# A second norm transposed through memory instead of by TensorE and ScalarE, and a first chunk computed in halves

### What is the reference?

```python
# x: (2, 2048, 512)
n = layernorm(x)
f, i_raw, g = n @ Wf, n @ Wi, n @ Wg
i = silu(i_raw) * sigmoid(-f)
o = scan over time of  o_t = sigmoid(f_t) * o_(t-1) + i_t
rms = o * rsqrt(mean(o * o) + 1e-5)
x1 = x + (rms * g_norm_weight * silu(g)) @ Wo
m = layernorm(x1)                                  # the second norm
logits = m @ gate_w.T                              # 8 experts, rank 16
w = the two largest of softmax(logits), normalised, times 16
lora = sum over experts of ((m @ A_e.T) * w_e) @ B_e.T
out = x1 + m @ W.T + lora
```

### What was edited?

In blocks 0 to 6 the second norm's result is written with its columns in another order, VectorE transposes its 32 by 32 squares, the queue of SyncE stores each tile to memory (x2_rows) and loads it back in four strips per half block; ScalarE and VectorE split what has landed. The last block is still transposed by TensorE. For tiles 2 and 3 of block 0, ScalarE computes the statistics from a sum that the residual's instruction leaves, and scales; VectorE only transposes. The order of residuals, statistics and norms at the end of block 0 changes. At the start, piece 1 of the weights is loaded before tiles 2 and 3 of x; VectorE takes the low part of piece 0 and GpSimd that of piece 1; TensorE computes the three projections of chunk 0 for the first 256 tokens around the transposes of tiles 2 and 3, then for the last 256.

```diff
     NSQ = P // SQ
-    MOVES = 2 * NSQ * NSQ
...
     stats_row = nc.dram_tensor("stats_row", [2 * NT, P], F32).ap()
+    x2_rows = nc.dram_tensor("x2_rows", [NT, P, D], F32).ap()
     hw_rows = nc.dram_tensor("hw_rows", [P, NSQ, P], F32).ap()
...
-            return is_block(b, 0) or is_block(b, NBLK - 1)
+            return b is not None and b.j == NBLK - 1
+
+        def by_dve(b, n):
+
+            return n + 1 if is_block(b, 0) else NT * b.j - NT // 2 + n + 1
...
-            return tp[1] if n % 2 else tp[0] if is_block(b, 0) else bank[QG]
+            return tp[1] if n % 2 else bank[QG]
...
-        moved = [ap.rearrange("p (k t) -> p k t", k=NK) for ap in (
-            stats_bc[:, :, :, :].rearrange("p n s t -> p (n s t)"), outb[:, :, :].rearrange("p n d -> p (n d)"))]
+        x2_in = [stats_bc[:, :, :, :].rearrange("p n s t -> p (n s t)"), outb[:, :, :].rearrange("p n d -> p (n d)")]
+
+        def by_tile(raw):
+
+            return raw.rearrange("p (n q k t) -> p k n q t", n=NT // 2, q=NSQ, k=NK)
+
+        def by_tile_quad(featT, i):
+
+            return half_of(featT, i).rearrange("p k (n q t) -> p k n q t", n=NT // 2, q=NSQ)
+
+        def x2_strip(i, r):
+
+            return (x2_in[i][r * SQ:(r + 1) * SQ].rearrange("p (n q f) -> p n q f", n=NT // 2, q=NSQ),
+                    x2_rows[i * NT // 2:(i + 1) * NT // 2, :, r * P:(r + 1) * P].rearrange("n (q e) f -> e n q f", e=SQ))
+
+        def by_strip(rows):
+
+            return rows.rearrange("p (r k e) -> p k r e", r=NSQ, k=NK)
...
+            def transpose_x2(b):
+                for i in range(2):
+                    for n in range(i * NT // 2, (i + 1) * NT // 2):
+                        sp.wait_ge(s_x2sq, NT * b.j + n + 1)
+                        sp.dma_start(x2_rows[n], xn[:, n, :]).then_inc(s_x2row, 16)
+                    if i == 1 and is_block(b, 0):
+                        sp.wait_ge(s_wlo, DVE_ALL - 1)
+                    sp.wait_ge(s_x2row, (NT * b.j + (i + 1) * NT // 2) * 16)
+                    for r in range(NSQ):
+                        dst, src = x2_strip(i, r)
+                        sp.dma_start(dst, src).then_inc(s_x2in[i], 16)
+
             def store_stats(b):
...
             load_group(0)
+            load_group(1)
             load_x_tile(2)
             load_x_tile(3)
-            for g in (1, 2, G1, G2):
+            for g in (2, G1, G2):
                 load_group(g)
             sp.dma_start(gn[:, :], gn_in).then_inc(s_gn, 16)
+            sp.wait_ge(s_wlo_pool, 1)
             load_group(G3)
...
                                         ALU.pow).then_inc(s_rstd1, 1)
-                if n == 1:
-                    split_weights(0, 1)
+                if n == 2:
+                    split_weights(1, 1)
...
                 for n in range(NT):
-                    pool.wait_ge(s_ve2, NT * now.j + n + 1)
+                    if is_block(now, 0) and n >= NT // 2:
+                        pool.wait_ge(s_ve2act, n - NT // 2 + 1)
+                    else:
+                        pool.wait_ge(s_ve2, by_dve(now, n))
                     nc.gpsimd.tensor_tensor(rstd2[:, n:n + 1], ve2[:, n:n + 1], minus_half[:, 0:1],
...
-            def x2_moves(b, i, groups):
-
-
-                act.wait_ge(s_x2sq, NT * (b.j - 1) + (i + 1) * NT // 2)
-                for q in groups:
-                    for r in range(NSQ):
-                        src = xn[q * SQ:(q + 1) * SQ, i * NT // 2:(i + 1) * NT // 2, :].rearrange(
-                            "p n (k r t) -> p k r n t", r=NSQ, t=SQ)[:, :, r]
-                        dst = moved[i][r * SQ:(r + 1) * SQ].rearrange(
-                            "p k (n q t) -> p k n q t", q=NSQ, t=SQ)[:, :, :, q]
-                        nc.scalar.activation(dst, src, ACT.Copy).then_inc(s_x2mv, 1)
-
             def x2_hi(b, i):
-                act.wait_ge(s_x2mv, MOVES * (b.j - 1) + (i + 1) * MOVES // 2)
-                nc.scalar.activation(half_of(x2T_h, i), moved[i], ACT.Copy).then_inc(s_t2hi, NT // 2)
+                act.wait_ge(s_x2in[i], NSQ * 16 * (b.j + 1))
+                nc.scalar.activation(by_tile_quad(x2T_h, i), by_tile(x2_in[i]), ACT.Copy).then_inc(s_t2hi, NT // 2)
             def t2_hi(b, n):
-                act.wait_ge(s_t2, n + 1 + (0 if is_block(b, 0) else NT))
+                act.wait_ge(s_t2, n + 1)
                 nc.scalar.activation(tile_of(x2T_h, n), by_chunk(bank_t2(b, n)), ACT.Copy).then_inc(s_t2hi, 1)
...
+            def norm2_stats(n):
+
+                i = n - NT // 2
+                act.wait_ge(s_x1, n + 1)
+                nc.scalar.activation(nmean2[:, i:i + 1], sum2[:, i:i + 1], ACT.Copy, scale=-1.0 / D).then_inc(s_nmean2, 1)
+                act.wait_ge(s_nmean2, i + 1)
+                if i == 0:
+                    act.wait_ge(s_wlo_pool, POOL_ALL)
+                    act.wait_ge(s_wlo, 6)
+                nc.scalar.activation(xn[:, n, :], x1[:, n, :], ACT.Identity, bias=nmean2[:, i:i + 1]).then_inc(s_cen2, 1)
+                act.wait_ge(s_cen2, i + 1)
+                if i == 1:
+                    act.wait_ge(s_ssq2, 1)
+                nc.scalar.activation(unread(BLOCKS[1], n), xn[:, n, :], ACT.Square,
+                                     accum_out=ssq2[:, i:i + 1]).then_inc(s_ssq2, 1)
+                act.wait_ge(s_ssq2, i + 1)
+                nc.scalar.activation(ve2[:, n:n + 1], ssq2[:, i:i + 1], ACT.Copy, bias=EPS, scale=1.0 / D).then_inc(s_ve2act, 1)
+
+            def norm2_scale(n):
+
+                act.wait_ge(s_rstd2, n + 1)
+                act.wait_ge(s_ssq2, 2)
+                if n > NT // 2:
+                    act.wait_ge(s_x2sq, n)
+                nc.scalar.activation(by_strip(scaled), xn[:, n, :].rearrange("p (k r e) -> p k r e", k=NK, r=NSQ), ACT.Copy,
+                                     scale=rstd2[:, n:n + 1]).then_inc(s_xn2act, 1)
+
             def expert_inputs(b):
...
             nc.scalar.activation(topw[:, :, 0], minus_half[:, :], ACT.Sigmoid).then_inc(s_table, 1)
-            for n in range(NT):
-                if n < 3:
-                    split_weights(n)
-                first_t1_hi(n)
+            split_weights(0)
+            first_t1_hi(0)
+            first_t1_hi(1)
+            split_weights(1)
+            split_weights(2)
+            first_t1_hi(2)
+            first_t1_hi(3)
...
                     return
-                moves = not transposed_by_pe(prev)
                 for c in range(NK):
                     forget(now, c)
-                    if moves and c == 0:
-                        x2_moves(prev, c, (0, 1))
                     put(now, c)
...
                         hw_store(prev)
-                    if moves and c == 1:
-                        x2_moves(prev, c, (0, 1))
-                    if moves and c == 0:
-                        x2_moves(prev, c, (2, 3))
+                    if is_block(prev, 0) and c == 0:
+                        norm2_stats(2)
                     output_gate(now, c)
+                    if is_block(prev, 0) and c == 0:
+                        norm2_stats(3)
+                        norm2_scale(2)
                     if c == 3:
                         hw_load(prev)
-                    if moves and c == 1:
-                        x2_moves(prev, c, (2, 3))
-                    if is_block(prev, 0) and c == 1:
-                        t2_hi(prev, 2)
-                        t2_hi(prev, 3)
                     if c == 2 and nxt is not None:
...
                     if is_block(prev, 0) and c == 0:
-                        t2_hi(prev, 0)
-                        t2_hi(prev, 1)
+                        norm2_scale(3)
                     og_hi(now, c)
-                    if moves and c < 2:
+                    if c < 2:
                         x2_hi(prev, c)
...
                 dve.wait_ge(s_t2hi, NT * b.j + (i + 1) * NT // 2)
-                nc.vector.tensor_tensor(half_of(x2T_l, i), moved[i], half_of(x2T_h, i).bitcast(F32),
+                nc.vector.tensor_tensor(by_tile_quad(x2T_l, i), by_tile(x2_in[i]), by_tile_quad(x2T_h, i).bitcast(F32),
                                         ALU.subtract).then_inc(s_t2lo, NT // 2)
...
                     dve.wait_ge(s_rr, b.j + 1)
+                by_act = is_block(b, 0) and n >= NT // 2
+                total = {"accum_out": sum2[:, n - NT // 2:n - NT // 2 + 1]} if by_act else {}
                 nc.vector.scalar_tensor_tensor(x1[:, n, :], bank_wo(n)[:, :], rr[:, n:n + 1], x[b.par][:, n, :],
-                                               ALU.mult, ALU.add).then_inc(s_x1, 1)
+                                               ALU.mult, ALU.add, **total).then_inc(s_x1, 1)
+
+            def residual_stats(b, n):
+
                 dve.wait_ge(s_x1, NT * b.j + n + 1)
...
                 dve.wait_ge(s_zero, 1)
-                dve.wait_ge(s_bn2, NT * b.j + n + 1)
+                dve.wait_ge(s_bn2, by_dve(b, n))
                 nc.vector.bn_aggr(mv2[:, n, :], bn2[:, n, :]).then_inc(s_mv2, 1)
```

(120 more changed lines are left out.)

### Where does the old version spend its time?

The page is one execution under the profiler, slowest core; times in us unless marked ns, Lnnn a source line. Parts: engine busy times, 40 slices in busy tenths (PEclk is TensorE's granted clock), DMA queues, the critical chain, the costliest instruction groups (busy, mean ns, idle before and its releaser), DMA issues.

```text
span 518.1 us, 7309 instructions
## 1 busy us (share of the span) xinstructions
PE 512.4 (99%) x2612; PEld 441.9 (85%) x2612; DVE 420.1 (81%) x803; ACT 283.8 (55%) x620; POOL 51.2 (10%) x71
## 2 busy tenths in 40 slices
PE   8999999999999999999999999999999999999997
PEld 7888789888899888998888988889888898898896
DVE  7898898789779895889858997688976989778574
ACT  5785245524894169921798209972299613973020
POOL 3211310002000020001100020000100002000110
PEclk9999999999999999999999999999999999999999
DMA  7831040222202240022400314003140220001202
GB/s 263 296 133 43 0 163 0 83 81 83 81 1 82 82 138 25 1 83 83 162 0 3 116 48 163 1 22 113 36 157 1 75 89 0 2 0 42 81 1 81
DMA packets 20980, 37.74 MB, mean 73 GB/s; under 512 B 2256, under 2 KB 6096, under 8 KB 20816
## 3 DMA queue, kind: packets, MB, share of 16 engines
q1 hardware_dynamic: 17920, 34.53, 18.7%
q10 hardware_dynamic: 3024, 2.75, 1.5%
HBM read 27.02 MB, written 10.25 MB: 72 GB/s over the span
## 4 chain that ended last, share of the span: by engine, by line
PE 98%; DMA 1%; DVE 1%; SPq 0%; issue 0%; DVEq 0%
PE psum_m L1020 11%; PE psum_m L1021 11%; PE psum_m L1022 11%; PE psum_f L1020 6%; PE psum_i L1021 6%; PE psum_i L1020 6%; PE psum_f L1022 6%; PE psum_i L1022 6%; PE psum_f L1021 6%; PE psum_g L1020 6%; PE psum_g L1021 6%; PE psum_g L1022 6%; PE psum_t L1020 4%; PE psum_t L1021 4%; PE psum_t L1022 3%; DMA x_seq<-in_x 1%
## 5 line engine op out<-in xcount | busy, mean ns | idle before, releaser
L1020 PE MATMUL psum_m<-wffn_h,x2T_h 128*128 128x324 f32 x188 | 58.8, 313 | 0.0
L1021 PE MATMUL psum_m<-wffn_l,x2T_h 128*128 128x324 f32 x188 | 58.4, 311 | 0.0
L1022 PE MATMUL psum_m<-wffn_h,x2T_l 128*128 128x324 f32 x188 | 58.4, 311 | 0.0
L470 ACT ACTIVATE decay<-psum_f 128x512 f32<-128x512 f32 x32 | 18.7, 584 | 60.6 <-PE psum_f L1022 60.4
L1020 PE MATMUL psum_f<-xnT_h,wproj_h 128*128 128x512 f32 (+1 forms) x132 | 51.7, 392 | 0.0
L1022 PE MATMUL psum_f<-xnT_h,wproj_l 128*128 128x512 f32 (+1 forms) x132 | 51.3, 388 | 0.0
L1021 PE MATMUL psum_f<-xnT_l,wproj_h 128*128 128x512 f32 (+1 forms) x132 | 51.2, 388 | 0.0
L1020 PE MATMUL psum_i<-xnT_h,wproj_h 128*128 128x512 f32 x128 | 50.7, 396 | 0.0
L1020 PE MATMUL psum_g<-xnT_h,wproj_h 128*128 128x512 f32 x128 | 50.7, 396 | 0.0
L1021 PE MATMUL psum_i<-xnT_l,wproj_h 128*128 128x512 f32 x128 | 50.6, 396 | 0.0
L1021 PE MATMUL psum_g<-xnT_l,wproj_h 128*128 128x512 f32 x128 | 50.6, 396 | 0.0
(11 more groups left out here) (185 smaller groups left out, 1243.8 us busy)
## 6 DMA issues: line engine op xcount, KB each, us to landing
x_seq<-in_x SPq DMA_DIRECT2D x7, 1024.0 KB, 5.5
xT<-in_xT SPq DMA_DIRECT2D x7, 1024.0 KB, 7.7
out<-outb SPq DMA_DIRECT2D x28, 256.0 KB, 2.0
stats_bc<-stats_row SPq DMA_DIRECT2D x7, 512.0 KB, 3.5
hw_rows<-h ACTq DMA_DIRECT2D x7, 256.0 KB, 2.1
x_seq<-in_x SPq DMA_DIRECT2D x4, 256.0 KB, 3.6
x<-in_wo SPq DMA_DIRECT2D x1, 1024.0 KB, 6.7
hw<-hw_rows SPq DMA_DIRECT2D x14, 64.0 KB, 2.0
```

The lines of the kernel that those rows point to most:

```text
L470: nc.scalar.activation(decay[:, :], bank[QF][:, :], ACT.Sigmoid).then_inc(s_decay, 1)
L1020: nc.tensor.matmul(dst, lh, rh, start=start and t == 0, stop=False)
L1021: nc.tensor.matmul(dst, lh, rl, start=False, stop=False)
L1022: last = nc.tensor.matmul(dst, ll, rh, start=False, stop=stop and t == len(terms) - 1)
```

### What were the times without the change?

| of the kernel before | |
|---|---|
| time, median of 3 runs | 520.58 us |
| the profiled execution's time, and its span | 519.94 us, 518.1 us |
| busy: TensorE, VectorE, ScalarE, GpSimd | 512.4, 420.1, 283.8, 51.2 us |
| TensorE's share of the chain that ended last | 98% |
| granted TensorE clock, mean over the span | 1.0 of full speed |
| ScalarE's moves of squares, 2 groups of 96 | 39.8 and 39.8 us |
| first matmul of chunk 0, block 0 | 11.39 us |
| first matmul of chunk 1, block 0 | 19.94 us |
| step between 512-column matmuls; 324-column | 0.233 us; 0.147 us |
| GpSimd, one rstd column | 0.55 to 0.79 us |
| VectorE, 128x512 low half; ScalarE, 128x512 high half | 0.69 us; 0.60 us |

### What did the forecast say?

TensorE, busy 99% of the span, was taken to bound the kernel. From 520.58 us, minus 0.9 for transposes leaving its queue, plus 0.55 lost at the start: 520.2 us, range 518.9 to 521.6.

### Did it help?

New time over old: 1.0029, so close to no change.

The changed kernel takes 521.67 us, the median of 13 runs (521.25 to 523.74), against 520.27 us (519.44 to 520.65, 13 runs): a ratio of 1.0029, interval 1.0021 to 1.0037. It is slower by 1.4 us. The forecast was 520.2 us, a gain of 0.35 us. The profiled execution took 521.91 us with a span of 520.0 us, 1.9 us over the span before.

The account below looks back on a forecast made before the run.

Parts of the forecast that it names:

- What bounds the kernel: Whole kernel: TensorE, busy 99% of the span; only its own queue and waits long enough to reach it move the time.
- The 80 us of moves that ScalarE lost: ScalarE's 32-partition moves, two groups of 39.8 us: off the path, since TensorE does not wait there.
- The transposes, 1.76 us: Block 0's second norm: 16 transposes leave TensorE's queue, eight about 0.88 us between chunk 1's psum_f and psum_i, 1.76 in all.
- How much of the 1.76 us arrives: Block 0's second norm, beside chunks 1 and 2: not all of the transposes' time is gained; 0.9 us kept.
- the wait for psum_g: Chunk 1: psum_g waits for VectorE's silu(g) of chunk 0, behind a transpose; starts near 71.4 us instead of 71.58.
- somewhat too: Chunk 2: the input half that ScalarE must then copy delays it somewhat; no size given.
- the time to the experts' matmuls, some 10 us: Trip through memory: some 10 us before the experts' matmuls at 83.7 us, so it should be hidden.
- The rival: Trip lands late in each of seven blocks, ScalarE's copy holding up sigmoids: 0.2 us per block, 521.7 us; slower: 0.20.
- The start, 0.55 us: Chunk 0: first matmul near 9.1 us, but GpSimd's late piece 1 and eight transposes end it near 20.5, not 19.94.
- VectorE's transpose wait for ScalarE's scaled tile: Before chunk 1's psum_g: ScalarE, free at 64.4 us, delivers after statistics, gate and scaling at 69.9 us; the transpose follows.

### Why was the prediction wrong?

Forecast: 1.76 us of transposes leave TensorE's queue, 0.9 us of this arrives, the start loses 0.55 us, 520.2 us in all. Measured: 521.67 us, 1.4 us slower.

The main cause of the 1.4 us: the change took 1.76 us of transposes out of TensorE's queue and put new waits into it, two of which make the loss; each is made by where one instruction stands in a helper engine's queue. GpSimd's low part of weight piece 1 stood behind an rstd that waits for tile 2, and TensorE stood for 1.29 us in the first projection. ScalarE's copy of the first half that comes back from memory stood ahead of the two sigmoids that free psum_f, and TensorE stood for 1.77 us before chunk 2 of block 1. With the first instruction moved ahead of that rstd the kernel took 520.56 us, with the copy moved one chunk later 519.66 us, with both 518.31 us, against 521.67 us for the change as it was and 520.3 us for the kernel before.

- **What bounds the kernel (TensorE; only what enters or leaves its queue, and waits that reach it, move the time): right.** The 80 us of moves that ScalarE lost brought nothing, and the trips through memory in blocks 1 to 6 cost nothing: from 77 us to 492 us TensorE stays 1.84 us behind, within 0.02 us.
- **The transposes, 1.76 us: right.** With the copy moved and the start as before, TensorE gained 1.75 us on the kernel before from chunk 1 to the first psum_i matmul of chunk 2 in block 1, where the transposes stood.
- **How much of the 1.76 us arrives ("I keep 0.9 us"): the step that failed most.** Measured in the changed kernel, the stretch from chunk 1 to chunk 2 of block 1 lost 0.71 us instead: some 2.47 us of gaps, among them waits of 0.53 us (psum_g) and 1.77 us (psum_f), for 1.76 us of transposes. The 0.9 us had no sum behind it: the wait for psum_g was foreseen, and the copy that comes before the sigmoids was named, as a delay "somewhat too", and not worked out. I took the time to the experts' matmuls, some 10 us, as the load's deadline; the real deadline is ScalarE's turn at 73.7 us, only 5.4 us after the squares are done at 68.33 us, while store and loads take 6.6 us, to 74.98. Then come 1.0 us of copy and 1.1 us of sigmoids before psum_f is free. Of the 1.77 us, 1.25 are the load being late; the rest is the copy itself.
- **The rival was that very mechanism, in the wrong measure.** It said that the load lands late in seven blocks at 0.2 us each. Its 521.7 us met the measured 521.67 us by chance. The load landed late for ScalarE in one of the seven, by 1.25 us, and in that one alone: during block 2 the squares are done at 126.01 us and ScalarE's turn is at 135.27 us, 9.3 us for the same trip, where block 1 leaves 5.4.
- **The start, 0.55 us: the mechanism was right, the size too small.** The step was that GpSimd takes weight piece 1 only after an rstd that waits for tile 2's variance. The variance was forecast for 10.1 us and GpSimd got it at 10.9; its piece was forecast to be ready at 12.2 us and was ready at 12.7; the first matmul was forecast for 9.1 us and started at 9.98; the chunk ended at 21.24 us instead of 20.5, a loss of 1.30 us. In two other profiled runs with this start and this order of GpSimd the first matmul came at 9.3 and 9.4 us and TensorE was 0.6 and 0.7 us behind, close to the forecast, so about half of the 1.30 us is that one execution.
- **Left out of the sum: VectorE's own queue.** With the new start its first scan begins 2.85 us later and its first residual of block 0 2.15 us later, more than TensorE's 1.30. VectorE's timeline in the kernel before, two rows:

```profile
19.42 1.28 DVE L736 TENSOR_TENSOR_SCAN o<-decay,carry,value 128x512 f32<-128x512 f32 x1
...
57.64 0.75 DVE L840 SCALAR_TENSOR_TENSOR x<-psum_m,rr,x_seq 128x512 f32<-128x512 f32 x1 [0.98 <-POOL rr L407]
```

The same two instructions in the kernel after:

```profile
22.27 1.28 DVE L790 TENSOR_TENSOR_SCAN o<-decay,carry,value 128x512 f32<-128x512 f32 x1
...
59.79 0.75 DVE L896 SCALAR_TENSOR_TENSOR x<-psum_m,rr,x_seq 128x512 f32<-128x512 f32 x1 [0.97 <-POOL rr L450]
```

Block 1's psum_g wait came from this: with the start of before it is not there. The prediction let VectorE's transpose wait for ScalarE's scaled tile. In the trace of the kernel after that tile is there at 70.42 us, and VectorE comes to it at 71.06, after its own scan:

```profile
69.71 0.71 ACT L589 ACTIVATE h<-xn,rstd 128x512 f32<-128x512 f32 x1
...
69.67 1.28 DVE L790 TENSOR_TENSOR_SCAN o<-decay,carry,value 128x512 f32<-128x512 f32 x1
70.99 0.15 DVE L793 COPY carry<-o 128x1 f32<-128x1 f32 x1
71.06 0.70 DVE L933 STREAM_TRANSPOSE xn<-h 128x512 f32<-128x512 f32 x1
```

So that the wait for psum_g was foreseen at all is in part luck: the engine was right, what held it was not.

With the new start alone, and no other part of the change, the kernel took 521.74 us, 1.36 us over before, though TensorE was only 0.72 us behind in block 0; the rest was a wait of 0.7 us for VectorE at 62 us, where the changed kernel has another order and does not wait.

The sum, in the changed kernel's trace: 1.30 us at the start, 0.17 us regained in block 1's first chunk (VectorE's low half of the input now comes before the statistics), 0.71 us lost by chunk 2: 1.84 us. The medians differ by less, 1.4 us; part of that is probably the late start of the profiled execution.

What stays open: why the two runs with the old start and the new norm gave back 0.47 and 0.26 us after chunk 2 of block 1, and the runs with the new start next to nothing. The losses sit where ScalarE waits longest for the LoRA's load: with the start put back alone it waited 2.88 us in block 1 (1.78 us before) and TensorE lost 0.34 us there, and 2.77 us in block 3 (0.25 us before) with 0.12 us lost; with the copy moved as well, 2.67 and 2.77 us with 0.03 and 0.14 us lost (0.09 us more went before that, by the end of the experts' first product of block 1's step). Waits up to 2.50 us in other blocks of these runs cost TensorE nothing. Why that load comes later in these runs was not isolated.

### What carries over to other kernels?

When a transfer is put in place of work on a busy engine, its deadline is not the matmul that uses the data but the turn of the first instruction that touches it: write down what stands behind that instruction in its queue, and add up store, issue and load against that time. An engine that is 10% busy, as GpSimd here, can still stop TensorE if one early item of its queue waits for something late; the order of its few instructions deserves the same care. And where a start is rearranged, follow every engine's backlog, not only TensorE's.

### What did the runs show of the hardware?

One trip through memory took 6.6 us in block 1, from the last squares to the last load: a store of 256 KB and then four loads of 128 KB, whose issue alone held SyncE's queue for 2.2 us (0.55 us each; 1.8 us in block 2); the median from issue to landing was 2.3 us for the store and 2.8 to 2.9 us for the loads. The Trainium skill, "DMA: Bandwidth & Descriptors", section "Anatomy of one DMA — SWDGE (gpsimd) path", gives about 2.0 us fixed and the bytes at 436 GB/s for a transfer that GpSimd issues; taken over to these, which SyncE issues, this makes an estimate of 2.6 us for the store and 2.3 us for a load. The measured store is a little faster than that, the loads, in 512-byte pieces and issued one right behind the other, slower.

VectorE's normalisation of one tile took 1.22 us while GpSimd's 1.26 us subtraction ran, and 0.54 us in the run where that subtraction was over before it (timelines of the kernel after and of the run with piece 1 earlier):

```profile
11.76 1.22 DVE L954 TENSOR_SCALAR xn<-x_seq,stats 128x512 f32<-128x512 f32 x1
```

```profile
9.70 0.68 DVE L946 BATCH_NORM_STATS2 bn<-x_seq 128x6 f32<-128x512 f32 x1
...
11.71 0.54 DVE L954 TENSOR_SCALAR xn<-x_seq,stats 128x512 f32<-128x512 f32 x1
```

The Trainium skill, "SBUF — State Buffer", section "SBUF: two separate sides", says that VectorE and GpSimd share a port pair as an exclusive lock for a whole instruction, and that VectorE takes part in this only in a mode that uses both ports or with two inputs from SBUF. The trace agrees: the slow one ends at 12.98 us, 0.29 us after GpSimd's end at 12.69, and the statistics at 9.70 us, which have one input, took their usual 0.68 us beside GpSimd's subtraction of 9.65 to 10.94 us. Which mode an instruction ran in no run here shows.
